# Constant products of TensorE in the bank of its next call, at 13 waits of a two-layer quantised FFN kernel

## The chip, the core and the metric

The kernel runs on one core of a Trainium2 chip. The metric is the device time of one launch in microseconds; the times are of several launches, and one more launch was recorded by the hardware profiler.

## What is computed

The input `x` is 64 batches of 64 tokens with 512 features. Two layers follow each other, each added to its input. In both, a token's batch picks a 64x64 matrix from a table (8 subjects in the first, 200 conditions in the second), which mixes the tokens of that batch; then comes a feed-forward block whose weights are rounded to -1, 0, 1 and whose activations are rounded to 8 bits per token.

```
x = x + ffn0(cond0(x))     # 512 -> 2048 -> 512: rms_norm, quantise, w1, silu, gelu, layer_norm,
                           # rms_norm, quantise, w2
x = x + ffn1(cond1(x))     # 512 -> 2048 -> 512: quantise, w_gate and w_up, silu(gate) * up,
                           # Walsh-Hadamard transform over 2048, quantise, w_down
weight_quant(w) = clip(round(w / mean|w|), -1, 1) * mean|w|
```

## The kernel before

**Tiles.** The 4096 rows are 32 tiles of 128 rows (two batches each). A tile goes through some 30 steps on five engines, and up to nine tiles are in flight. In call names, the first index is the tile where a tile is named: `cond1` of tile 0 is "x1 of tile 0" by the name of its bank.

**Weights.** Five weight matrices of 4 MB are loaded in four chunks each while the first tiles start. Each chunk is measured (`magnitude`), scaled by the matrix's mean (`total_of` on TensorE, `mean_of` on VectorE), rounded, clipped to three values, turned by TensorE (`turn_weight`, eight 128x128 transposes into one PSUM bank, twice a chunk, so 40 calls numbered `weight 0` to `weight 39`), and placed in its SBUF tile by VectorE (`place`, L1329), which counts up the semaphore `w_ready`, in the order of the numbers.

**Order.** Every engine has its order written out by hand: `step(u, i)` is one period, in which a call for tile `i - k` stands behind `if has(u, i - k)`; the first twelve periods are unrolled with plain numbers, ten more pairs run in a hardware loop, and `finish()` lists what remains of tiles 24 to 31. Engines run in order and wait on counting semaphores.

**PSUM.** All eight banks are shared by many uses (the table `BANKS`). Before TensorE writes a bank, `bank_free(what, part, u, tile)` (L1882) makes it wait until the use before it in that bank has been read.

**Steps that the prediction speaks of.** Line numbers are those of the profile of before.
- First layer: `cond0` (TensorE, L1908, one 128x512 product in f32, which shows as two instructions), `keep_x0` (ScalarE, L916, empties the bank and raises `xc0_ready`), `turn_x0` (L1914), `take_x0` (ScalarE, L934), `up1` (four products of four matmuls, L1926), `scale_up1` (VectorE, L1409), `silu_h` and `gelu_h` (ScalarE), `centre` and `norm` (VectorE, L1419, L1429) with `rstd_h` on GpSimd (L612) between them, `round_h` (ScalarE, L961), `turn_h` (L1914), `take_h` (ScalarE, L968), `second` (L1991), `residual1` (VectorE, L1447, raises `x1_ready`).
- Second layer: `cond1` (L1943, f32), `gate` and `up2` (L1926), `turn_inter`, `had128` (L1979), four `butterfly` stages and `amax_y` (VectorE, L1389, L1390, L1497), `round_y` (ScalarE, L1025), `turn_y` (L1914), `take_y` (ScalarE, L1009, raises `hq1_ready`), `down` (a bias product, L2014, and 16 matmuls, L1991), `residual2` (VectorE, L1509, raises `y_ready`), `store_y` (SyncE).

VectorE ends its list like this, so that the residual of tile 30 stands behind all butterflies of tile 31:

```
butterfly2(0, 31)
butterfly3(0, 31)
butterfly4(0, 31)
amax_y(0, 31)
residual2(0, 30)
residual2(0, 31)
```

In period 6, on the same engine, `place(DOWN, 1, 0)`, the placing of `weight 34` and the 35th in all, stands just ahead of `residual1` of tile 0.

Of the kernel before, what the change touches and what calls it, by code (L numbers as in the profile page):

```python
# [13 lines left out]
P = 128  # L14
# [9 lines left out]
def adaln_ffn_kernel(  # L24
# [40 lines left out]
    def done(u, tile, per, k=None):  # L65

        return u * (2 * per) + (per * tile + (per if k is None else k))

    def first(u, tile):

        return isinstance(u, int) and u == 0 and tile == 0
# [9 lines left out]
    with ExitStack() as ctx:  # L81
        def sb(name, shape, dt=F32):
            return ctx.enter_context(nc.sbuf_tensor(name, shape, dt))
# [18 lines left out]
        ident = sb("ident", [P, P])  # L102
        ident_16 = sb("ident_16", [P, P], F16)
        had = sb("had", [P, P])
        ones = sb("ones", [P, P])
# [17 lines left out]
        x1 = [sb(f"x1_{n}", [P, D]) for n in range(2)]  # L123
# [97 lines left out]
        def bank(what, part=0):  # L221

            return next(psum_bank for psum_bank, users in zip(banks, BANKS) if (what, part) in [user[:2] for user in users])

        def user_before(users, what, part, u, tile):

            at = [user[:2] for user in users].index((what, part))
            if isinstance(u, int):
                now, found, step_end = (tile + users[at][2], at), None, (LOOP_TO, 0)
                if now >= step_end:  # L230
                    last = LAST_SQUARES if users is SQUARES else next(last for last in LAST_USERS if (what, part, tile) in last)
                    n = last.index((what, part, tile))
                    if n:
                        return last[n - 1]
                    now = step_end
                for n, (before, part_before, lag) in enumerate(users):
                    if before in ONCE:
                        tile_before = 0
                    else:
                        tile_before = min(now[0] - lag - (n >= now[1]), TILES - 1)  # L240
                    then = (tile_before + lag, n)
                    if tile_before >= 0 and then < now and (found is None or then > found[0]):
                        found = then, before, part_before, tile_before
                return found[1:] if found else (None, 0, 0)
            for back in range(1, len(users) + 1):
                before, part_before, lag = users[(at - back) % len(users)]
                if before not in ONCE:
                    return before, part_before, tile + users[at][2] - lag + (at - back) // len(users)
# [91 lines left out]
        def issued(table, engine, parts):  # L340

            return max((n + 1 for n, part in enumerate(table[engine]) if part in parts), default=0)

        def turned(k, n):

            return 2 * (CHUNKS * k + n) + 2
# [9 lines left out]
        def ternary(k, n):  # L356

            return raw_part(k, n).bitcast(F16).rearrange("p (h a c) -> p h a c", h=2, a=2)[:, :, 0, :]
# [1479 lines left out]
        def _(pe):  # L1838

            pe.wait_ge(one_hot_made, 2)  # L1840
            for n in range(PER_TILE):
                nc.tensor.matmul(banks[0][n * C:(n + 1) * C, 0:TILES], bias_table[:, :], one_hot[:, n::PER_TILE],
                                 start=True, stop=True).then_inc(bias_summed, 1)
# [2 lines left out]

            def total_of(k):

                for engine in ("act", "dve"):
                    if issued(MAGNITUDES, engine, [(k, n) for n in range(CHUNKS)]):  # L1850
                        pe.wait_ge(w_abs[engine], issued(MAGNITUDES, engine, [(k, n) for n in range(CHUNKS)]))
                bank_free("total", k, 0, 0)
                nc.tensor.matmul(bank("total", k)[:, 0:CHUNKS], ones[:, :], wsum[:, k, :], start=True, stop=True)\
                    .then_inc(w_total, 1)

            def turn_weight(k, n, h):

                by_rows = weights[k][2]
                m = CHUNKS * k + n
                pe.wait_ge(w_clipped, m + 1)  # L1860
                bank_free("weight", 2 * m + h, 0, 0)
                for b in range(8):

                    at = (2 * h + b % 2) * D + b // 2 * P if by_rows else (8 * h + b) * P
                    last = nc.tensor.transpose(bank("weight", 2 * m + h)[:, :].bitcast(F16)[:, b * P:(b + 1) * P],
                                               ternary(k, n)[:, at // (2 * D), at % (2 * D):at % (2 * D) + P], ident_16[:, :])
                last.then_inc(w_turned, 1)
# [14 lines left out]
            def bank_free(what, part, u, tile):  # L1882

                users = next(users for users in BANKS if (what, part) in [user[:2] for user in users])
                before, part_before, tile_before = user_before(users, what, part, u, tile)
                if before == "sums":
                    pe.wait_ge(sums_made, 2)
                elif before == "weight":
                    pe.wait_ge(w_ready, part_before + 1)
                elif before == "total":  # L1890
                    pe.wait_ge(mean_steps, 2 * part_before + 1)
                elif before == "had" and part_before < 2:
                    pe.wait_ge(low_ready, done(u, tile_before, 2, part_before + 1))
                elif before == "had":
                    pe.wait_ge(fly_done, done(u, tile_before, 10, 2 * (part_before - 1)))
                elif before:
                    read, per = READ[before]
                    if isinstance(read, list):
                        pe.wait_ge(read[part_before], done(u, tile_before, 1))
                    else:  # L1900
                        pe.wait_ge(read, done(u, tile_before, per, part_before + 1))

            def cond0(u, tile):
                par = tile % 2
                pe.wait_ge(x_loaded[par], (u + tile // 2 + 1) * 16)
                pe.wait_ge(cw0_loaded[par], (u + tile // 2 + 1) * 32)
                bank_free("x0", 0, u, tile)
                nc.tensor.matmul(bank("x0")[:, :], cw0[par][:, :], x_sb[par][:, :], start=True, stop=True)\  # L1908
                    .then_inc(cond0_done, 1)
# [13 lines left out]
            def product(dst, x_t, w_t, n, product_sem):  # L1923

                for k in range(KD):
                    last = nc.tensor.matmul(dst[:, :], x_t[:, k, :], w_t[:, k, n * D:(n + 1) * D],  # L1926
                                            start=(k == 0), stop=(k == KD - 1))
                last.then_inc(product_sem, 1)

            def up1(u, tile, n):  # L1930
                if first(u, tile):
                    pe.wait_ge(w_ready, turned(W1, n))
                if n == 0:
                    pe.wait_ge(xq0_ready, done(u, tile, 1))
                bank_free("up1", n, u, tile)
                product(bank("up1", n), xq0_t, w1_t, n, up1_done)

            def cond1(u, tile):
                par = tile % 2
                pe.wait_ge(cw1_loaded[par], (u + tile // 2 + 1) * 32)  # L1940
                pe.wait_ge(x1_ready, done(u, tile, 1))
                bank_free("x1", 0, u, tile)
                nc.tensor.matmul(bank("x1")[:, :], cw1[par][:, :], x1_of(u, tile)[:, :], start=True, stop=True)\  # L1943
                    .then_inc(cond1_done, 1)
# [36 lines left out]
                last.then_inc(had_done, 1)  # L1981

            def turn_h(u, tile, n):
                pe.wait_ge(hr_ready, done(u, tile, 1))
                bank_free("h", n, u, tile)
                turn(bank("h", n)[:, :].bitcast(F16), low(hid_of(u, tile)), 8 * n, 8, ident_16, ht0_done)
# [14 lines left out]
                partial(bank("second"), hq0_t, w2_t, n, ffn0_done)  # L2001

            def turn_y(u, tile, n):
                pe.wait_ge(yr_ready, done(u, tile, 1))
                bank_free("y", n, u, tile)
                turn(bank("y", n)[:, :].bitcast(F16), low(fly1), 8 * n, 8, ident_16, ht1_done)

            def down(u, tile, n):
                if n == 0 and first(u, tile):
                    pe.wait_ge(sums_made, 2)  # L2010
                pe.wait_ge(hq1_ready, done(u, tile, 2, n // 2 + 1))
                if n == 0:
                    bank_free("down", 0, u, tile)
                    nc.tensor.matmul(bank("down")[:, :], sum_factors[:, :], sum_rows[:, :], start=True, stop=False)  # L2014
                partial(bank("down"), hq1_t, down_t, n, ffn1_done)
# [415 lines left out]
```

## Time and profile before

| | us |
|---|---|
| median of 3 runs | 1031.92 (1031.52 to 1032.08) |
| the profiled execution, its own time | 1029.96 |
| its span, first to last instruction | 1028.1 |
| TensorE busy | 924.9 (90%) |
| VectorE busy | 919.9 (89%) |
| ScalarE busy | 928.1 (90%) |
| GpSimd busy | 431.9 (42%) |
| mean granted TensorE clock | 0.977 |

Busy times are of the whole span. The granted clock is 1.00 at 2.4 GHz and 0.50 at 1.2 GHz. The profiled execution took 1.96 us less than the median of the runs, and 1.86 us of its time lie outside the span.

### The profile page before, as it was taken

The page shows a single profiled execution, that of the slowest core. Times are in us where ns is not written, and L with a number is a line of the kernel's source. Part 1 is how long each engine was busy: PE and PEld are TensorE (multiplying, and loading weights), DVE is VectorE, ACT ScalarE, POOL GpSimd, SP SyncE. Part 2 cuts the span into 40 slices and gives each one's busy share as a digit, 9 for nine tenths or more (in the row PEclk, how much of TensorE's full clock was granted, in tenths as well). Part 3 has the DMA queues.
Part 4 walks back from the last instruction along what each step waited for, and adds up shares of the span by engine and source line. Part 5 has one row for each costly group of instructions (what it writes and reads, how often), then busy time and mean ns, then how long its engine had stood idle before and what let it go on. Part 6 is the DMA issues. An engine that isn't in the chain of part 4 may idle for free. (4 is left out here: it accounts for less than half of the span.)

```text
span 1028.1 us, 19417 instructions
## 1 busy us (share of the span) xinstructions
PE 924.9 (90%) x5788; PEld 549.2 (53%) x5886; DVE 919.9 (89%) x965; ACT 928.1 (90%) x1073; POOL 431.9 (42%) x814
## 2 busy tenths in 40 slices
PE   1557699999999999999999999999999999998994
PEld 0434455555555555555555555555555555555562
DVE  2988889999999999999999999999999999999874
ACT  6888879999999999999999999999999999999752
POOL 0023344444445545544454545545544453443310
PEclk9977899999999999999999999999999999999997
DMA  9791000100111111101001111111101010000000
GB/s 358 257 400 33 24 11 23 34 23 24 35 34 34 33 33 33 33 23 32 32 13 33 33 33 33 33 33 33 33 22 32 14 46 23 22 23 24 11 11 21
DMA packets 32495, 52.33 MB, mean 51 GB/s; under 512 B 12228, under 2 KB 12484, under 8 KB 31044
## 3 DMA queue, kind: packets, MB, share of 16 engines
q1 hardware_dynamic: 32452, 51.79, 14.7%
q8 instruction: 23, 0.38, 0.2%
q14 instruction: 20, 0.16, 0.0%
HBM read 43.39 MB, written 8.39 MB: 50 GB/s over the span
## 5 line engine op out<-in xcount | busy, mean ns | idle before, releaser
L1926 PE MATMUL pB<-gate_up_t,xq_t 128*128 128x512 bf16 x993 | 235.2, 379 | 2.3 <-ACT arena L999 0.5
L1926 PEld LDWEIGHTS pB<-gate_up_t,xq_t 128*128 128x128 bf16 x1024 | 98.7, 98 | 114.2 <-ACT arena L999 0.9
L1926 PE MATMUL pB<-w_t,xq_t 128*128 128x512 bf16 x505 | 132.9, 386 | 17.5 <-ACT arena L990 10.9
L1914 PE MATMUL pB<-ident,arena 128*128 128x128 f16 (+1 forms) x1520 | 132.5, 239 | 12.5 <-ACT arena L1025 9.5
L1914 PEld LDWEIGHTS pB<-ident,arena 128*128 128x128 f16 (+1 forms) x1520 | 120.7, 113 | 33.0 <-ACT arena L1025 11.1
L1979 PE MATMUL pB<-had,arena 128*128 128x128 f32 x1024 | 133.4, 278 | 1.2 <-ACT arena L999 0.7
L1979 PEld LDWEIGHTS pB<-had,arena 128*128 128x128 f32 x1024 | 125.1, 192 | 14.7 <-ACT arena L990 5.0
L1991 PE MATMUL pB<-down_t,arena 128*128 128x512 bf16 x481 | 125.6, 385 | 2.2 <-issue 0.8
L1991 PE MATMUL pB<-w_t,hq_t 128*128 128x512 bf16 x483 | 120.1, 380 | 4.1 <-ACT hq_t L968 1.4
L1389 DVE TENSOR_TENSOR arena<-arena 128x1024 f32<-128x1024 f32 x96 | 117.3, 1222 | 3.6 <-PE pB L1914 0.8
L1390 DVE TENSOR_TENSOR arena<-arena 128x1024 f32<-128x1024 f32 x96 | 116.7, 1216 | 0.0
L1409 DVE SCALAR_TENSOR_TENSOR arena<-pB,col,b_rows 128x512 f32<-128x512 f32 x124 | 91.9, 741 | 3.2 <-PE pB L1926 3.2
L1926 PEld LDWEIGHTS pB<-w_t,xq_t 128*128 128x128 bf16 x512 | 48.0, 99 | 85.3 <-ACT arena L990 24.5
L990 ACT ACTIVATE arena<-pB,col 128x512 f32<-128x512 f32 x128 | 83.8, 682 | 10.0 <-PE pB L1926 9.6
L1467 DVE TENSOR_TENSOR arena<-arena,pB 128x512 f32<-128x512 f32 x128 | 83.3, 678 | 9.2 <-PE pB L1926 5.6
L569 POOL TENSOR_SCALAR col<-col 128x1 f32<-128x1 f32 x32 | 15.6, 487 | 176.2 <-ACT scratch L922 176.0
L999 ACT ACTIVATE arena<-pB 128x512 f32<-128x512 f32 x128 | 77.7, 608 | 7.3 <-PE pB L1914 7.3
L1991 PEld LDWEIGHTS pB<-w_t,hq_t 128*128 128x128 bf16 x512 | 46.4, 98 | 66.1 <-ACT hq_t L968 19.5
L961 ACT ACTIVATE arena<-arena,col 128x2048 f32<-128x2048 f32 x31 | 62.1, 2004 | 19.8 <-POOL col L637 19.7
L1009 ACT ACTIVATE arena<-pB,powers 128x1024 bf16<-128x1024 f16 x64 | 71.0, 1115 | 9.1 <-PE pB L1914 9.1
L1429 DVE SCALAR_TENSOR_TENSOR arena<-arena,col,lnb_rows 128x2048 f32<-128x2048 f32 x31 | 72.9, 2352 | 4.2 <-POOL col L612 1.2
L1991 PEld LDWEIGHTS pB<-down_t,arena 128*128 128x128 bf16 x512 | 48.0, 99 | 49.0 <-issue 10.5
(129 smaller groups left out, 1848.7 us busy)
## 6 DMA issues: line engine op xcount, KB each, us to landing
x<-in_x_dram SPq DMA_DIRECT2D x32, 256.0 KB, 2.7
xb<-in_x_dram SPq DMA_DIRECT2D x32, 256.0 KB, 2.6
out_dram<-arena SPq DMA_DIRECT2D x32, 256.0 KB, 2.0
gate_up_t<-in_L_ffn_w_dram SPq DMA_DIRECT2D x4, 1024.0 KB, 8.8
arena<-in_L_ffn_w_dram SPq DMA_DIRECT2D x4, 1024.0 KB, 13.2
arena<-in_L_ffn_w_gate_dram SPq DMA_DIRECT2D x4, 1024.0 KB, 19.4
arena<-in_L_ffn_w_up_dram SPq DMA_DIRECT2D x4, 1024.0 KB, 8.0
arena<-in_L_ffn_w_down_dram SPq DMA_DIRECT2D x4, 1024.0 KB, 10.0
```

What stands on the lines that cost most here:

```text
L990: nc.scalar.activation(inter[:, n * D:(n + 1) * D], bank("gate", n)[:, :], ACT.Silu, scale=c("dg", tile % 2)).then_inc(silu1_ready, 1)
L999: nc.scalar.activation(inter_t[:, 4 * n:4 * n + 4, :].rearrange("p h t -> p (h t)"), bank("inter", n)[:, :], ACT.Copy).then_inc(it_ready[n ...
L1009: nc.scalar.activation(hq1_t[:, 8 * n:8 * n + 8, :].rearrange("p k t -> p (k t)"), bank("y", n)[:, :].bitcast(F16), ACT.Relu, scale=-1.0, ...
L1389: nc.vector.tensor_tensor(s, a, b, ALU.add).then_inc(fly_done, 1)
L1390: nc.vector.tensor_tensor(d, a, b, ALU.subtract).then_inc(fly_done, 1)
L1409: nc.vector.scalar_tensor_tensor(hid_of(u, tile)[:, cols], bank("up1", n)[:, :], c("d0", tile % 2), b1_rows[:, cols], ALU.mult, ALU.add).t ...
L1429: nc.vector.scalar_tensor_tensor(h, h, c("rstd", tile % 2), lnb_rows[:, :], ALU.mult, ALU.add)\
L1467: nc.vector.tensor_tensor(inter[:, cols], inter[:, cols], bank("up2", n)[:, :], ALU.mult)\
L1914: last = nc.tensor.transpose(dst[:, b * P:(b + 1) * P], src[:, (first + b) * P:(first + b + 1) * P], eye[:, :])
L1926: last = nc.tensor.matmul(dst[:, :], x_t[:, k, :], w_t[:, k, n * D:(n + 1) * D], start=(k == 0), stop=(k == KD - 1))
L1979: last = nc.tensor.matmul(bank("had", n)[:, b * P:(b + 1) * P], inter_t[:, 4 * n + b, :], had[:, :], start=(b == 0), stop=(b == 3), skip_g ...
L1991: last = nc.tensor.matmul(dst[:, :], x_t[:, k, :], w_t[:, k, :], start=(k == 0 and w_t is not down_t), stop=(k == KI - 1))
```

## The change

A table names 13 calls of TensorE, and for each a number of products. A new function, called first in `total_of`, `turn_weight`, `up1`, `cond1`, `turn_h`, `turn_y` and `down`, looks the call up; where it finds it, it waits for the call's bank as `bank_free` does, and multiplies `ones` by `ident` (both 128x128 in f32) into the bank's first 128 columns, so many times. The call then goes on as before, and overwrites them. No other engine's order changes.

```
+            IDLE_PRODUCTS = {("weight", 8, 0): 8, ("weight", 14, 0): 4, ("weight", 16, 0): 6, ("weight", 20, 0): 9,
+                       ("total", 3, 0): 4, ("up1", 0, 1): 6, ("weight", 29, 0): 6, ("weight", 30, 0): 8,
+                       ("h", 0, 0): 3, ("x1", 0, 0): 24, ("x1", 0, 1): 3, ("y", 0, 31): 33, ("down", 0, 31): 3}
+
+            def idle_products(what, part, u, tile):
+
+                count = IDLE_PRODUCTS.get((what, part, tile), 0) if isinstance(u, int) else 0
+                if count:
+                    bank_free(what, part, u, tile)
+                for _ in range(count):
+                    nc.tensor.matmul(bank(what, part)[:, 0:P], ones[:, :], ident[:, :], start=True, stop=True)
...
             def cond1(u, tile):
+                idle_products("x1", 0, u, tile)
                 par = tile % 2
                 pe.wait_ge(cw1_loaded[par], (u + tile // 2 + 1) * 32)
                 pe.wait_ge(x1_ready, done(u, tile, 1))
...
             def turn_y(u, tile, n):
+                idle_products("y", n, u, tile)
                 pe.wait_ge(yr_ready, done(u, tile, 1))
                 bank_free("y", n, u, tile)
...
             def down(u, tile, n):
+                if n == 0:
+                    idle_products("down", 0, u, tile)
```

What `bank_free` waits for at each place follows from `BANKS` and `LAST_USERS`:

| call | products | the bank's use before, and the wait |
|---|---|---|
| weight 8 | 8 | total of w2: `mean_steps` 3 |
| weight 14 | 4 | weight 11: `w_ready` 12 |
| weight 16 | 6 | x0 of tile 0: `xc0_ready` 1 |
| weight 20 | 9 | weight 10: `w_ready` 11 |
| total of w_up | 4 | weight 15: `w_ready` 16 |
| up1 of tile 1, part 0 | 6 | weight 23: `w_ready` 24 |
| weight 29 | 6 | x0 of tile 2: `xc0_ready` 3 |
| weight 30 | 8 | weight 27: `w_ready` 28 |
| h of tile 0 | 3 | up1 of tile 1, part 2: `pre_ready` 7 |
| x1 of tile 0 | 24 | weight 34: `w_ready` 35 |
| x1 of tile 1 | 3 | up2 of tile 0, part 1: `inter_ready` 2 |
| y of tile 31, part 0 | 33 | down of tile 30: `y_ready` 31 |
| down of tile 31 | 3 | y of tile 31, part 0: `hq1_ready` 63 |

TensorE around `cond1` of tile 0 before (`x` and `cw` are its operands; the rows above it are `turn_weight` and `up1`):

```order
L1865 MATMUL pB<-ident,arena 128x128 [waits w_ready,w_clipped]
L1865 MATMUL pB<-ident,arena 128x128 x7
L1926 MATMUL pB<-w_t,xq_t 128x512 [waits w_ready]
L1926 MATMUL pB<-w_t,xq_t 128x512 x3
L1943 MATMUL pB<-x_0,cw_0 128x512 [waits w_ready,x1_ready,cw1_loaded0]
L1914 MATMUL pB<-ident,xc 128x128 [waits w_ready,xr0_ready]
```

and the same place with the change (`ident,ones` are the products):

```order
L1867 MATMUL pB<-ident,arena 128x128 [waits w_ready,w_clipped]
L1867 MATMUL pB<-ident,arena 128x128 x7
L1941 MATMUL pB<-w_t,xq_t 128x512 [waits w_ready]
L1941 MATMUL pB<-w_t,xq_t 128x512 x3
L1916 MATMUL pB<-ident,ones 128x128 [waits w_ready]
L1916 MATMUL pB<-ident,ones 128x128 x23
L1960 MATMUL pB<-x_0,cw_0 128x512 [waits w_ready,x1_ready,cw1_loaded0]
L1929 MATMUL pB<-ident,xc 128x128 [waits w_ready,xr0_ready]
```

Twenty-four products stand ahead of the f32 product, and the wait for the bank, `w_ready`, has moved in front of the first of them.

TensorE at its end before (`turn_y` of tile 31 in two calls, then `down`):

```order
L1991 MATMUL pB<-down_t,arena 128x512 x3
L1914 MATMUL pB<-ident,arena 128x128 [waits y_ready,yr_ready]
L1914 MATMUL pB<-ident,arena 128x128 x7
L1914 MATMUL pB<-ident,arena 128x128 [waits hq1_ready,yr_ready]
L1914 MATMUL pB<-ident,arena 128x128 x7
L2014 MATMUL pB<-sum_rows,sum_factors 128x512 [waits hq1_ready]
```

and with the change:

```order
L2009 MATMUL pB<-down_t,arena 128x512 x3
L1916 MATMUL pB<-ident,ones 128x128 [waits y_ready]
L1916 MATMUL pB<-ident,ones 128x128 x32
L1929 MATMUL pB<-ident,arena 128x128 [waits y_ready,yr_ready]
L1929 MATMUL pB<-ident,arena 128x128 x7
L1929 MATMUL pB<-ident,arena 128x128 [waits hq1_ready,yr_ready]
L1929 MATMUL pB<-ident,arena 128x128 x7
L1916 MATMUL pB<-ident,ones 128x128 [waits hq1_ready]
L1916 MATMUL pB<-ident,ones 128x128 x2
L2035 MATMUL pB<-sum_rows,sum_factors 128x512 [waits hq1_ready]
```

Thirty-three products stand ahead of the first transposes, behind a wait for `y_ready` alone, and three ahead of the bias product, behind the same `hq1_ready` that it waits for.

## Rows read from the trace of the kernel before

**Rows 1.** Page, parts 1 and 2: busy time, and the granted clock in 40 slices.
```profile
PE 924.9 (90%) x5788; PEld 549.2 (53%) x5886; DVE 919.9 (89%) x965; ACT 928.1 (90%) x1073; POOL 431.9 (42%) x814
...
PEclk9977899999999999999999999999999999999997
```

**Rows 2.** Windows: us, busy per engine, granted clock third from the end; a middle tile.
```profile
410.40:436.80 26.40, 25.75 (x163) 15.29 (x165) 24.94 (x27) 25.40 (x31) 13.72 (x25) 1.00 0.10 32
```

**Rows 3.** Windows around the start of cond1 of tile 0.
```profile
106.80:111.50 4.70, 0.00 (x0) 0.00 (x0) 4.60 (x4) 4.28 (x5) 2.90 (x3) 1.00 0.00 0
112.00:118.50 6.50, 3.33 (x17) 2.14 (x17) 4.95 (x8) 4.21 (x6) 3.56 (x8) 0.50 0.15 40
118.50:119.00 0.50, 0.50 (x9) 0.50 (x7) 0.50 (x2) 0.47 (x1) 0.23 (x1) 0.74 0.00 0
```

**Rows 4.** Timeline of these (start, us, engine, line, in brackets idle before and releaser).
```profile
113.73 0.68 DVE L1329 TENSOR_SCALAR down_t<-pB 128x1024 bf16<-128x1024 f16 x1
114.33 0.74 DVE L1447 SCALAR_TENSOR_TENSOR x<-pB,col,xb 128x512 f32<-128x512 f32 x1
...
115.17 2.04 PE L1943 MATMUL pB<-x,cw 128*128 128x512 f32 x2 [8.42 <-DVE x L1447]
...
118.96 1.08 PE L1908 MATMUL pB<-x,cw 128*128 128x512 f32 x2
...
119.88 1.03 PE L1991 MATMUL pB<-w_t,hq_t 128*128 128x512 bf16 x4
```

**Rows 5.** Timeline, TensorE from cond0 of tile 3, and a later VectorE wait.
```profile
94.65 2.05 PE L1908 MATMUL pB<-x,cw 128*128 128x512 f32 x2
...
96.50 1.06 PE L1865 MATMUL pB<-ident,arena 128*128 128x128 f16 x8
...
101.92 0.69 DVE L1329 TENSOR_SCALAR down_t<-pB 128x1024 bf16<-128x1024 f16 x1 [2.29 <-PE pB L1865]
```

**Rows 6.** Windows after the last down but one.
```profile
1007.60:1009.50 1.90, 0.00 (x0) 0.00 (x0) 1.87 (x3) 0.00 (x0) 0.00 (x0) 1.00 0.00 0
1010.00:1023.00 13.00, 6.23 (x27) 3.05 (x28) 3.25 (x3) 4.12 (x3) 1.36 (x4) 0.50 0.06 21
1023.00:1023.50 0.50, 0.50 (x3) 0.23 (x2) 0.00 (x0) 0.00 (x0) 0.00 (x0) 0.71 0.00 0
```

**Rows 7.** Timeline of the last two tiles' ends.
```profile
1001.71 0.62 PE L1914 MATMUL pB<-ident,arena 128*128 128x128 f16 x8 [0.73 <-ACT arena L1025]
...
1004.15 3.40 PE L1991 MATMUL pB<-down_t,arena 128*128 128x512 bf16 x15 [0.16 <-issue]
...
1012.55 0.74 DVE L1509 SCALAR_TENSOR_TENSOR arena<-pB,col,x 128x512 f32<-128x512 f32 x1
...
1014.27 2.00 ACT L1025 ACTIVATE arena<-arena,col 128x2048 f32<-128x2048 f32 x1 [9.79 <-POOL col L693]
...
1016.33 1.89 PE L1914 MATMUL pB<-ident,arena 128*128 128x128 f16 x16 [8.77 <-ACT arena L1025]
...
1019.17 5.64 PE L1991 MATMUL pB<-down_t,arena 128*128 128x512 bf16 x16
```

**Rows 8.** Timeline, early waits, 39 to 91 us.
```profile
39.30 2.74 PE L1865 MATMUL pB<-ident,arena 128*128 128x128 f16 x24 [5.05 <-DVE arena L1359]
...
50.05 1.49 PE L1865 MATMUL pB<-ident,arena 128*128 128x128 f16 x16 [2.19 <-ACT xc L916]
...
64.26 0.75 DVE L1409 SCALAR_TENSOR_TENSOR down_t<-pB,col,b_rows 128x512 f32<-128x512 f32 x1 [1.77 <-PE pB L1926]
...
73.20 0.81 PE L1926 MATMUL pB<-w_t,xq_t 128*128 128x512 bf16 x3 [2.03 <-DVE gate_up_t L1329]
...
80.40 2.66 POOL L612 TENSOR_TENSOR col<-col,powers 128x1 f32<-128x1 f32 x1
...
84.64 1.01 PE L1865 MATMUL pB<-ident,arena 128*128 128x128 f16 x8 [1.99 <-ACT xc L916]
...
90.29 0.61 PE L1865 MATMUL pB<-ident,arena 128*128 128x128 f16 x8 [2.94 <-DVE gate_up_t L1329]
```

More of the change, by code:

```diff
@@ L1847, in total_of @@
             def total_of(k):
+                idle_products("total", k, 0, 0)
                 for engine in ("act", "dve"):
@@ L1859, in turn_weight @@
                 m = CHUNKS * k + n
+                idle_products("weight", 2 * m + h, 0, 0)
                 pe.wait_ge(w_clipped, m + 1)
@@ L1930, in up1 @@
             def up1(u, tile, n):
+                idle_products("up1", n, u, tile)
                 if first(u, tile):
@@ L1983, in turn_h @@
             def turn_h(u, tile, n):
+                idle_products("h", n, u, tile)
                 pe.wait_ge(hr_ready, done(u, tile, 1))
```

## Prediction

> **What bounds the kernel now.** I read the page first. TensorE, VectorE and ScalarE are each busy for some 90% of the span, and the granted clock is full in nearly every slice but some of the first and the last [rows 1]. Then a middle tile by windows: TensorE is busy for 25.75 of 26.40 us, ScalarE for 25.40, VectorE for 24.94, all at full clock [rows 2]. So the middle has no room, and whatever makes its start later makes its end later. What can be won lies in the first 130 us and in the last 20.
>
> Next the windows and the timeline where the products stand. From 106.8 to 111.5 us TensorE does nothing and its clock is still full; from 112.0 to 118.5 it is at 0.50, and it rises inside 118.5 to 119.0, I take 118.7 [rows 3]. In between it waits 8.42 us for `residual1` of tile 0 and starts `cond1` at 115.17 [rows 4]. At the end the clock is full until 1009.5, 0.50 from 1010 to 1023, and rises just after [rows 6]; TensorE has waited 8.77 us for `round_y` of tile 31 when it starts the last transposes at 1016.33 [rows 7]. So the slow clock is real, and the last 8.5 us of TensorE's work pay for it: first transposes to last matmul take 8.48 us there (1016.33 to 1019.17 + 5.64) and 5.84 us for tile 30 at full clock (1001.71 to 1004.15 + 3.40) [rows 7].
>
> **What one product costs.** It is f32, 128 columns. The nearest rows are `cond0`, f32 with 512 columns, a quarter of which I take: at full clock 118.96 to the next call at 119.88, 0.92 us, so **0.23** [rows 4]; at half clock 94.65 to 96.50, 1.85 us, so **0.46** [rows 5].
>
> **Where a product can run.** The wait for the bank now stands ahead of the products. They fill a wait only if the bank is free when the wait begins; where the bank's reader is itself what TensorE waits for, they run after the wait, and everything queued behind them on TensorE is late by their whole length. The question at each place is therefore when the bank comes free.
>
> At six places it is early: weight 8, 14 and 20, the total of w_up, h of tile 0, x1 of tile 1. The longest, weight 8, has 5.05 us of waiting for clips [rows 8] and 8 products, 3.7 us even at half clock. These cost nothing as long as the waits stay as long as they are; if a wait shrinks, at most one place's products, 2.1 us for the nine of weight 20 at full clock, stick out.
>
> At seven it is late.
>
> *x1 of tile 0, 24 products.* The bank needs the 35th placing, `place` of weight 34, which VectorE does at 113.73 to 114.41, right before `residual1` (114.33 to 115.07) [rows 4]. So the products start at 114.45, not at 106.8: only the last 0.7 us of the 8.42 is used. At half clock until 118.7 nine of them run (4.25 / 0.46), the other 15 at full clock take 3.4 us, end 122.1: `cond1` is 6.9 us late. In exchange what TensorE did between 115.17 and 118.7 at half clock, 3.5 us, now takes half, 1.75. Net **+5.2**. Behind it on TensorE are `turn_x0` of tile 3 and `turn_h` of tile 1, so ScalarE's next steps wait, and VectorE for those; tile 0's whole second layer hangs on it, and I see no engine that would run ahead. Bounds: +3.0 if all 24 run at full clock (5.5 us, end 119.95), +8.6 if all run at half.
>
> *y of tile 31, 33 products.* The bank was that of `down` of tile 30, read by `residual2` of tile 30, which stands behind all butterflies of tile 31: 1012.55 to 1013.29 [rows 7]. So the products start at 1013.3, at half clock, 3.0 us before the data at 1016.3. The clock rose 3.5 us after the restart at 115.17 [rows 3, 4] and 6.9 us after that at 1016.33 [rows 6, 7]. By the first the 33 products take 9.3 us (7.6 slow ones, 25.4 fast ones), by the second 11.0; I take the middle, 10.2, since nothing tells the two apart here, end 1023.5. Then the tail at full clock, 5.84, and three more products behind `take_y` in `down`, 0.7: last matmul at 1030.0 against 1024.8. **+5.2** (4.3 to 6.0). Lowest bound +2.6, if the clock were full for all 33 (7.6 us); the highest, +13.6, if it never rose (15.2 us, and then 8.48 + 1.4 for the rest), which I leave out, since under load it rose both times.
>
> The Trainium skill (TensorE: Matmul & The Clock Gate, section "Why this matters for your kernels") advises against idle gaps between bursts of matmuls, because an idle TensorE falls back to its lower clock. By that rule alone the tail would lose its slow stretch and get 2.0 us shorter instead of 5.2 us longer. The trace agrees with the rule (the clock fell once the last matmul of tile 30 was done [rows 6]), and still sets it aside here, because of when the bank is free.
>
> *Weight 16 and 29, 6 each; up1 of tile 1, 6; weight 30, 8.* The waits of 2.19, 1.99, 2.03 and 2.94 us end with the very step that frees the bank, `keep_x0` (L916) or `place` (L1329) [rows 8]. So 26 products run late: 6.0 us at full clock, 12.0 at half. Little of it reaches the path, as VectorE and ScalarE lead there. Weight 16: the placings behind it come some 2 us later, but the nine products of weight 20 and the total's four then fill the next waits, so that `up1` of tile 0 can run at full clock, and VectorE's wait for it, 1.77 us [rows 8], goes; about 0. Up1 of tile 1: `scale_up1` is 1.3 us late, and so is `centre` of tile 0; GpSimd's `rstd_h`, which took 2.66 us beside `centre` [rows 8], is then done earlier, which gives back most; +0.5. Weight 29: its placing is the last of five in VectorE's list, behind that of weight 27 on which weight 30 waits; 0. Weight 30 and h: 11 products, 2.5 us at full clock, make `turn_h` and `take_h` of tile 0 later by about 1, but TensorE, without slow stretch behind it, then catches up before VectorE waits for it at 101.92 [rows 5]; ScalarE's lateness leaves +0.2. Together **+0.7**. Bounds: -2 (only the 1.77 us wait goes), +6 (all 26 at full clock on the path).
>
> **Sum.** 0.7 + 5.2 + 5.2 = +11.1 us on the profiled execution's 1029.96: 1041.1. The median of the runs is 1.96 above that execution, so I give **1043.0** for the median. No change can be told from a measurement of this kernel within about 0.2%, 2.1 us.
>
> **Rivals.**
> 1. *Faster: the products run inside the waits and hold the clock.* This is decided by the bank: placing 35 would have to end by 109.6 (5.5 us before 115.17) and `residual2` of tile 30 by 1008.7 (7.6 us before 1016.3). Then x1 gives 1.75, the tail 2.64 - 0.7 = 2.0, `up1` of tile 0 1.8, the slow `cond0` of tile 3 0.9 [rows 4, 5]: 1031.92 - 6.5 = 1025.4. For it: every slow stretch in the rows is one that follows idleness. Against: VectorE ends these two steps 5 us too late, by an order that is not changed. The skill's rule above is this rival's mechanism. 6%.
> 2. *The lateness at x1 is made good in the middle.* A tile leaves TensorE 0.65 us without work [rows 2]; were TensorE not the engine that sets the pace, 5 us could melt over 25 tiles. Then only the tail and the 0.7 remain: 1031.92 + 5.9 = 1037.8. Against: all engines wait on tile 0 at that point, so they are late together. 12%.
> 3. *The early products count in full*: +6 in place of +0.7, 1048.3. For it: VectorE waits for TensorE at 64.26 and at 101.92 [rows 5, 8]. Against: its own list is what it works off between. 7%.
> 4. *Costs and gains cancel to within 2 us.* It needs the lowest bound of all three terms (+3.0 + 2.6 - 2 = +3.6) and more. 3%.
>
> **Numbers.** The forecast, both long places late, 72%. Its range by the bounds (the clock's moment at both places, the early sum) is 1037 to 1048; this takes in the second rival and leaves out the others, some 16%. Faster 6%, same 3%, slower 91%.
>
> **What would show it.** Products at x1 starting after 114, not at 107, and `cond1` some 7 us later with TensorE continuous before it. At the end products from about 3 us before the data of tile 31, still running when `round_y` is done, so that the last transposes wait for TensorE, and the last 16 matmuls at full clock. Between them every tile shifted by the same 5 to 6 us. The forecast is wrong if the products start when TensorE runs dry, if `residual2` of tile 30 comes earlier, or if the shift melts between 150 and 950 us.

## The result, and the profile after

The median of the changed kernel is 1044.36 us (1043.59 to 1045.12, 4 runs) against 1031.99 (1031.52 to 1032.08): the ratio is 1.0121, with a 95% interval from 1.0107 to 1.0134, so 12.4 us slower. The forecast was 1043.0, from 1037 to 1048. The profiled execution took 1045.12 us, with a span of 1043.3, 0.8 above its median; that of before stood 2.0 below. So the two profiles differ by 15.2 us, 2.8 more than the medians. One run of all those below, of the kernel with the products at x1 moved, took 1406.81 us at a mean clock of 0.659: its ratio leaves it out, its median of 12 runs counts it, and why it was so slow stays open.

The page of the changed kernel, parts 1 and 2, for [rows 1]:

```profile
PE 950.6 (91%) x6019; PEld 577.9 (55%) x6120; DVE 920.0 (88%) x965; ACT 927.9 (89%) x1073; POOL 430.9 (41%) x814
...
PEclk9988899999999999999999999999999999999998
```

TensorE is busy for 25.7 us more, the mean granted clock is a little higher (0.982 against 0.977), VectorE and ScalarE do the same work as before, and the time is longer. Where it went is read at three places, and then at the early ones.

**The start of tile 0's second layer.** Timeline of the changed kernel, for [rows 4]; L1916 are the products, L1960 is `cond1`:

```profile
119.07 0.68 DVE L1329 TENSOR_SCALAR down_t<-pB 128x1024 bf16<-128x1024 f16 x1
119.67 0.74 DVE L1447 SCALAR_TENSOR_TENSOR x<-pB,col,xb 128x512 f32<-128x512 f32 x1
119.80 7.72 PE L1916 MATMUL pB<-ident,ones 128*128 128x128 f32 x48 [9.44 <-DVE down_t L1329]
...
127.36 1.02 PE L1960 MATMUL pB<-x,cw 128*128 128x512 f32 x2
...
129.33 1.08 PE L1923 MATMUL pB<-x,cw 128*128 128x512 f32 x2
```

The 24 products (48 instructions, two to an f32 product) start 50 ns after the 35th placing ends, and while `residual1` is still at work. `cond1` could have started at about 120.5; it starts at 127.36. The wait ahead of the products, 9.44 us, is as empty as it was. The windows after it:

```profile
114.00:124.00 10.00, 4.20 (x19) 4.20 (x20) 7.66 (x8) 6.02 (x5) 6.53 (x11) 0.50 0.08 26
124.50:128.00 3.50, 3.50 (x30) 3.15 (x29) 0.00 (x0) 0.00 (x0) 0.00 (x0) 1.00 0.00 0
```

The clock had fallen at 114.0 and rose at 124.2: 4.4 of the 7.56 us of products went by at half clock.

**The middle.** `residual2` of tile 0 (L1509 before and after) in the timeline of before and of after:

```profile
173.02 0.75 DVE L1509 SCALAR_TENSOR_TENSOR arena<-pB,col,x 128x512 f32<-128x512 f32 x1 [1.10 <-issue]
```

```profile
183.88 0.75 DVE L1509 SCALAR_TENSOR_TENSOR arena<-pB,col,x 128x512 f32<-128x512 f32 x1 [1.09 <-issue]
```

Here the changed kernel is 10.86 us late; at `residual2` of tile 30 (1012.55 [rows 7], 1023.44 below) it is 10.89 late, and at none of the 29 tiles between does the lateness leave 10.86 to 10.90. Nothing is made good in the middle, and nothing is added.

**The end.** Timeline of the changed kernel, for [rows 7]:

```profile
1023.44 0.74 DVE L1509 SCALAR_TENSOR_TENSOR arena<-pB,col,x 128x512 f32<-128x512 f32 x1
...
1024.24 9.26 PE L1916 MATMUL pB<-ident,ones 128*128 128x128 f32 x66 [4.10 <-DVE arena L1509]
...
1025.16 2.00 ACT L1025 ACTIVATE arena<-arena,col 128x2048 f32<-128x2048 f32 x1 [9.79 <-POOL col L693]
1033.34 1.06 PE L1929 MATMUL pB<-ident,arena 128*128 128x128 f16 x16
...
1035.15 0.94 PE L1916 MATMUL pB<-ident,ones 128*128 128x128 f32 x6 [0.76 <-ACT arena L1009]
...
1036.56 3.40 PE L2009 MATMUL pB<-down_t,arena 128*128 128x512 bf16 x15 [0.16 <-issue]
1040.06 0.75 DVE L1509 SCALAR_TENSOR_TENSOR arena<-pB,col,x 128x512 f32<-128x512 f32 x1 [15.88 <-PE pB L2009]
```

The 33 products start when `residual2` of tile 30 is done and end at 1033.34; the data of tile 31 is there at 1027.16. The windows around them:

```profile
1020.20:1025.30 5.10, 1.06 (x9) 1.06 (x10) 3.95 (x3) 0.14 (x1) 1.30 (x4) 1.00 0.05 18
1025.40:1028.70 3.30, 3.30 (x17) 3.30 (x17) 0.00 (x0) 1.76 (x1) 0.00 (x0) 0.50 0.10 38
1028.80:1033.30 4.50, 4.50 (x42) 4.50 (x42) 0.00 (x0) 0.00 (x0) 0.00 (x0) 1.00 0.00 0
```

The clock is full when the products start, falls 1.1 us later, and is back for the last 4.5 us of them. From then on all is at full clock: first transposes to last matmul take 6.62 us (1033.34 to 1036.56 + 3.40), against 8.48 before. The last `residual2` is 15.16 late, so the end adds 4.27.

**The early places.** That leaves 5.3 us which were there before the first of these places: the 35th placing is at 119.07 instead of 113.73. Timeline of before, and then of the changed kernel, for [rows 8]:

```profile
74.04 0.75 DVE L1409 SCALAR_TENSOR_TENSOR arena<-pB,col,b_rows 128x512 f32<-128x512 f32 x1 [1.21 <-PE pB L1926]
...
88.87 3.07 DVE L1329 TENSOR_SCALAR gate_up_t<-pB 128x1024 bf16<-128x1024 f16 x5
...
92.34 0.57 ACT L934 ACTIVATE xq_t<-pB 128x512 bf16<-128x512 f16 x1
```

```profile
72.83 2.79 PE L1916 MATMUL pB<-ident,ones 128*128 128x128 f32 x12 [1.72 <-DVE gate_up_t L1329]
...
75.84 1.11 PE L1941 MATMUL pB<-w_t,xq_t 128*128 128x512 bf16 x3 [0.22 <-issue]
...
76.99 0.75 DVE L1409 SCALAR_TENSOR_TENSOR arena<-pB,col,b_rows 128x512 f32<-128x512 f32 x1 [4.21 <-PE pB L1941]
...
92.78 3.16 PE L1916 MATMUL pB<-ident,ones 128*128 128x128 f32 x16 [3.27 <-DVE gate_up_t L1329]
...
96.83 0.69 DVE L1329 TENSOR_SCALAR gate_up_t<-pB 128x1024 bf16<-128x1024 f16 x1 [2.91 <-PE pB L1867]
...
97.17 0.60 ACT L934 ACTIVATE xq_t<-pB 128x512 bf16<-128x512 f16 x1 [2.28 <-PE pB L1929]
```

At `up1` of tile 1 the six products start at 72.83, the clock falls at 73.0, and they take 3.0 us to the call's next matmuls; `scale_up1` (L1409) comes at 76.99 instead of 74.04, 2.95 late, after `scale_up1` of tile 0 had been on time (64.21 against 64.26). At weight 30 the eight start at 92.78 and the clock falls at 93.5. Two engines wait for what stands behind them. VectorE's placing of weight 30, the fifth of the row of five before, is at 96.83 after a wait of 2.91 us: the four ahead of it are 2.58 late, this one 5.57 (91.26 before). And `take_x0` of tile 2 (L934) on ScalarE is at 97.17 instead of 92.34.

### The profile page after: what moved, and what is told of

It is laid out like the page before. It is cut to its first block and busy times, and to the rows that moved or that the text cites. A ratio compares the mean times of both kernels' runs of the same rounds, so it can differ in the third digit from the quotient of the medians.

```text
span 1043.3 us, 19882 instructions
## 1 busy us (share of the span) xinstructions
PE 950.6 (91%) x6019; PEld 577.9 (55%) x6120; DVE 920.0 (88%) x965; ACT 927.9 (89%) x1073; POOL 430.9 (41%) x814
## 5 line engine op out<-in xcount | busy, mean ns | idle before, releaser
L1409 DVE SCALAR_TENSOR_TENSOR arena<-pB,col,b_rows 128x512 f32<-128x512 f32 x124 | 92.0, 742 | 6.2 <-PE pB L1941 6.2
```

The lines of the kernel that those rows point to most:

```text
L1409: nc.vector.scalar_tensor_tensor(hid_of(u, tile)[:, cols], bank("up1", n)[:, :], c("d0", tile % 2), b1_rows[:, cols], ALU.mult, ALU.add).t ...
```

## Experiments

All are made of the changed kernel by its table, or by the bank that the products go to; where only some places are named, the others have no products. Ratios are to the kernel before, run on the same chip.

**Which places cost.** The 13 places in three groups and the early group of four:

```
# six free places
IDLE_PRODUCTS = {("weight", 8, 0): 8, ("weight", 14, 0): 4, ("weight", 20, 0): 9,
                 ("total", 3, 0): 4, ("h", 0, 0): 3, ("x1", 0, 1): 3}
# only x1
IDLE_PRODUCTS = {("x1", 0, 0): 24}
# only the end
IDLE_PRODUCTS = {("y", 0, 31): 33, ("down", 0, 31): 3}
# only the early four
IDLE_PRODUCTS = {("weight", 16, 0): 6, ("up1", 0, 1): 6, ("weight", 29, 0): 6, ("weight", 30, 0): 8}
```

> Only the six places whose bank comes free early keep their products (weight 8, 14 and 20, the total of w_up, h of tile 0, x1 of tile 1: 33 products); the other seven are without. Theory A (a product costs where it stands behind a bank that comes free late, and nothing where it fills a wait): 1030.5 to 1032.5 us, so no change or up to 1.5 us faster where the clock is held. Rival B (every product costs TensorE time wherever it stands, 12.4 us for 117): 33 x 0.106 = +3.5, 1035.5 us.

Measured: 1029.59 us, ratio 0.9983 (0.9972 to 0.9994), 1.8 us faster. (The six have 31 products, not 33: Rival B stands at +3.3.) Theory A holds, and these places do more than cost nothing. Timeline of this kernel:

```profile
53.34 3.20 PE L1914 MATMUL pB<-ident,ones 128*128 128x128 f32 x18
...
59.87 1.03 PE L1939 MATMUL pB<-w_t,xq_t 128*128 128x512 bf16 x4
...
60.93 0.75 DVE L1409 SCALAR_TENSOR_TENSOR down_t<-pB,col,b_rows 128x512 f32<-128x512 f32 x1
```

In this execution the nine products of weight 20 fill the wait from 53.34, the clock is full from 55.4, `up1` of tile 0 runs at full clock, and VectorE's `scale_up1` follows its own work with no wait, where it had waited 1.77 us for TensorE [rows 8]: 60.93 instead of 64.26.

> Only the 24 products at x1 of tile 0, in its own bank. Theory A: they start at about 114.4 us, behind the 35th placing, end at about 122, and the run is 5 us slower: 1037 us (1036 to 1038.5), with every later tile shifted by as much. Rival B: 24 x 0.106 = +2.5, 1034.5 us. Rival C (lateness at tile 0 is made good in the middle): under +1.5, 1032 to 1033.5 us.

Measured: 1036.00 us, ratio 1.0045 (1.0031 to 1.0058), +4.6 us. In this execution `cond1` starts at 120.82 against 115.17, and tile 0's `residual2` is 4.34 late, tile 30's 4.56. Theory A; Rival C falls, as its +1.5 lies below the interval (+3.2 to +6.0), and so does Rival B's +2.5.

> Only the 33 products at y of tile 31 and the 3 at down of tile 31. Theory A: nothing moves before 1013 us; the products start behind residual2 of tile 30 at 1013.3, take 9 to 11 us, and the last 16 matmuls run at full clock: +4 to +6, 1036 to 1038 us. Rival B: 36 x 0.106 = +3.8, 1035.8 us. Were the products early and the clock held, 2 us faster, 1030 us.

Measured: 1035.07 us, ratio 1.0035 (1.0023 to 1.0046), +3.6 us, a little under what I expected. Between A and B it does not decide; it does rule out that the products run early and hold the clock. In its profile the products take 9.10 us, as in that of the change, and in the same way: at full clock at first, at half from 1015.8 to 1019.2, then at full.

> Only the four early places whose bank comes free late (weight 16 and 29, up1 of tile 1, weight 30: 26 products). By the profile of the changed kernel they are the term that I had too small: +0.7 in the sum, +5 in that execution. Theory A: their products run after the wait and most of them reach the path through VectorE and ScalarE: +3 to +6, 1035 to 1038 us. If my sum was right and the lateness before tile 0's x1 comes from elsewhere (from the six free places or the loads): 0 to +1, 1032 to 1033 us.

Measured: 1035.26 us, ratio 1.0036 (1.0024 to 1.0049), +3.7 us. The early term is real, and it is these four places.

The four groups together give -1.8 + 4.6 + 3.6 + 3.7 = +10.1 us, of the 12.4 that the change costs.

**Which of the early four.** One place each, in its own bank:

```
IDLE_PRODUCTS = {("up1", 0, 1): 6}       # only up1
IDLE_PRODUCTS = {("weight", 30, 0): 8}   # only weight 30
```

> Only the 6 products at up1 of tile 1, part 0, in their own bank. In the profile of the changed kernel VectorE's scale_up1 after them comes 2.95 us late, and 2.58 us of that reach ScalarE's square_v of tile 0. If this place carries most of the early loss: +2 to +3 us, 1033 to 1034 us. By my sum: +0.5 us. If weight 30 and the others carry it: under +1 us.

Measured: 1033.98 us, ratio 1.0013 (1.0001 to 1.0024), +1.3 us. The interval, +0.1 to +2.5, takes in both my +0.5 and the +2 that the profile of the change suggested, so this does not decide between them. In this execution the products ran at full clock:

```profile
73.62 1.60 PE L1914 MATMUL pB<-ident,ones 128*128 128x128 f32 x12 [1.72 <-DVE gate_up_t L1329]
75.28 0.81 PE L1939 MATMUL pB<-w_t,xq_t 128*128 128x512 bf16 x3
```

They take 1.66 us to the next call, and the placing behind them (weight 24), set against before, loses 1.36 us on the one ahead of them; in the profile of the change the clock fell into them, and the same six took 3.0.

> Only the 8 products at weight 30, in its own bank. By my sum, with h of tile 0, +0.2 us. If their whole length (1.8 us at full clock, up to 3 across a fall of the clock) reaches the path through turn_x0, turn_h and ScalarE: +2 to +3 us. With +1.5 for up1 of tile 1 this would account for the 3.7 us of the four early places.

Measured: 1034.64 us, ratio 1.0023 (1.0013 to 1.0034), +2.4 us. With `up1` this makes 3.7, which is what the four cost together, each figure to some 1.2 us either way; so weight 16 and weight 29 cost nothing that shows in the medians. At weight 29 the profile of the change agrees: the placing is no later than the three ahead of it. At weight 16 it does not: in the profile of the four, set against before, the placing of weight 16 loses 2.7 us on the one ahead of it, and 1.0 of that is left at the placing of weight 21; the products of weight 20 that I had counted on to set this off are not in that kernel. Timeline of the kernel with weight 30 alone:

```profile
91.24 3.79 PE L1914 MATMUL pB<-ident,ones 128*128 128x128 f32 x16 [4.08 <-DVE gate_up_t L1329]
...
94.82 1.06 PE L1867 MATMUL pB<-ident,arena 128*128 128x128 f16 x8
...
96.30 0.60 ACT L934 ACTIVATE xq_t<-pB 128x512 bf16<-128x512 f16 x1 [2.79 <-PE pB L1927]
```

Eight products take 3.58 us here, at half clock: they stand behind a wait of 4.08 us, in which the clock had fallen at 89.3. ScalarE's `take_x0` of tile 2 waits for the `turn_x0` behind them 2.79 us.

**The bank alone.** The same products, in a bank that is free when the wait begins: that of a later call of TensorE, whose user before has been read. The order of the calls and the counts stay.

```
+            MOVED = {("weight", 16, 0): ("weight", 17, 0), ("up1", 0, 1): ("weight", 26, 0),
+                     ("weight", 29, 0): ("up1", 3, 1), ("weight", 30, 0): ("second", 0, 0),
+                     ("x1", 0, 0): ("x0_t", 0, 3), ("y", 0, 31): ("second", 0, 31),
+                     ("down", 0, 31): ("second", 0, 31)}
...
+                to, to_part, to_tile = MOVED.get((what, part, tile), (what, part, tile))
                 if count:
-                    bank_free(what, part, u, tile)
+                    bank_free(to, to_part, u, to_tile)
                 for _ in range(count):
-                    nc.tensor.matmul(bank(what, part)[:, 0:P], ones[:, :], ident[:, :], start=True, stop=True)
+                    nc.tensor.matmul(bank(to, to_part)[:, 0:P], ones[:, :], ident[:, :], start=True, stop=True)
```

> Only the 24 products at x1 of tile 0, but in the bank of turn_x0 of tile 3, free since the placing of weight 32 at 102.6 us. Theory A (the late bank is what costs): they run from 106.8 to about 112.4 us inside the wait, cond1 starts when it did, and what follows it runs at full clock: -1 to -2 us against before. Rival B (24 products cost TensorE time wherever they stand): as slow as in their own bank, +4 to +5 us. A third way: the clock falls before the data comes all the same, 0.

Measured: 1032.03 us, ratio 0.9991 (0.9977 to 1.0005). The +4.6 us are gone, so Rival B falls at this place, but the gain that Theory A names does not show. The third way it is:

```profile
107.36 5.52 PE L1917 MATMUL pB<-ident,ones 128*128 128x128 f32 x48
...
115.95 1.74 PE L1961 MATMUL pB<-x,cw 128*128 128x512 f32 x2 [3.07 <-DVE x L1447]
```

```profile
112.90:115.90 3.00, 0.00 (x0) 0.00 (x0) 3.00 (x5) 1.01 (x3) 2.14 (x7) 1.00 0.00 0
116.30:119.60 3.30, 3.30 (x21) 2.05 (x20) 1.88 (x4) 3.15 (x4) 1.09 (x2) 0.50 0.28 84
```

The products end 3.07 us before `residual1` is done; TensorE is idle again, the clock falls at 116.3, just after `cond1` has started, and stays low until 119.7.

> Only the products at y and down of tile 31, but in the bank of second, which has no later use. Theory A: the 33 run from 1007.6 to about 1015.3 us, before the data at 1016.3, and the clock stays full: the tail gets 2.6 us shorter less what the three products at down stick out, -1.2 to -2.6 us against before. Rival B: +3.5 us as in their own bank.

Measured: 1030.41 us, ratio 0.9980 (0.9968 to 0.9992), -2.1 us. Theory A; 36 products that cost 3.6 us in one bank win 2.1 in another.

> Only the four early places (weight 16 and 29, up1 of tile 1, weight 30: 26 products), in banks that are free when the wait begins. Theory A: the +3.7 us that they cost in their own banks goes, and -0.5 to -2 us is left from a clock held at full. Rival B (26 products cost wherever they stand): +3 to +4 us.

Measured: 1031.45 us, ratio 0.9995 (0.9986 to 1.0004). The +3.7 us are gone; a gain on top is not shown.

> All 117 products of the change, the seven late places moved to banks that are free when the wait begins. Theory A: everything that was lost comes back and the held clock is left as gain: -1.75 of the six free places, -1 to -2 at x1, -1.2 to -2.6 at the end, -0.5 to -2 for the early four, in all -4 to -7 us against before, about 1025.5 us. Rival B (117 products cost by their number): +12 us as in the change.

Measured: 1027.14 us, ratio 0.9947 (0.9929 to 0.9965), 5.5 us faster than before, and so faster than both kernels. Its end, in the timeline:

```profile
1006.67 7.53 PE L1917 MATMUL pB<-ident,ones 128*128 128x128 f32 x66
...
1015.60 1.07 PE L1930 MATMUL pB<-ident,arena 128*128 128x128 f16 x16 [1.40 <-ACT arena L1025]
...
1018.05 3.40 PE L2010 MATMUL pB<-down_t,arena 128*128 128x512 bf16 x15 [0.16 <-issue]
```

The 33 products end 1.40 us before the data, and what follows runs at full clock: 5.85 us from first transposes to last matmul. Set against the profile of before, this execution is 0.70 us ahead at `residual2` of tile 0, 0.72 at that of tile 30 and 3.36 at that of tile 31: what it wins, it wins in the main at the end. The gain at `up1` of tile 0 that the kernel with the six free places had is absent here:

```profile
56.26 0.62 PE L1867 MATMUL pB<-ident,arena 128*128 128x128 f16 x8 [1.91 <-DVE arena L1359]
...
63.37 0.75 DVE L1409 SCALAR_TENSOR_TENSOR down_t<-pB,col,b_rows 128x512 f32<-128x512 f32 x1 [1.77 <-PE pB L1942]
```

The nine products of weight 20 run at full clock here, from 52.12, and TensorE then stands idle for 1.91 us ahead of the next transposes; the clock falls at 57.6, and VectorE waits 1.77 us for `up1`, as before the change.

> The kernel with all late places moved to free banks, but with 42 products at x1 of tile 0 instead of 24, and none at down of tile 31. With 24 the products there ended 4.8 us before cond1, the clock fell in between, and cond1 ran at half clock. Theory A: 42 products take 9.7 of the 10.3 us of that wait, the clock stays full (-1.75 us), and the three products at down no longer stand behind take_y (-0.7 us): 2 to 2.5 us faster than with 24, 7 to 8 us faster than before. If holding the clock at x1 is worth nothing on the path: -0.7 us against the moved kernel, -6 against before.

```
-  ("x1", 0, 0): 24, ... ("down", 0, 31): 3
+  ("x1", 0, 0): 42
```

Measured: 1026.99 us, ratio 0.9946 (0.9934 to 0.9958): the same as with 24, so the expected further 2 us do not show in the median. In its profile the held clock is there:

```profile
106.58 9.54 PE L1917 MATMUL pB<-ident,ones 128*128 128x128 f32 x84
...
114.33 0.74 DVE L1447 SCALAR_TENSOR_TENSOR x<-pB,col,xb 128x512 f32<-128x512 f32 x1
...
115.96 1.02 PE L1961 MATMUL pB<-x,cw 128*128 128x512 f32 x2
```

`cond1` takes 1.02 us at full clock, against 2.04 with 24 products. It starts 1.83 us later than there (114.13), and by tile 0's `residual2` only 0.25 us of that are left, so holding the clock gave back 1.6. It started later for two reasons. `residual1` is 1.05 us later than with 24 products (114.33 against 113.28), and 0.83 of that was there at the placing of weight 23, at 72 us, in code that the two kernels share. And the products run past it: `residual1` is done at 115.07, `cond1` started 0.10 us after that in the kernel before [rows 4], here 0.89; 42 are some three too many. Nor do the three products at `down` cost what I expected: without them the end takes 5.85 us, as with them, since TensorE waits there for `take_y` all the same. How much each of these takes from the median stays open: the runs of either kernel spread over 3 us.

## Why the prediction was right, and where a term was wrong

- *The bank comes free late at seven places, so their products run after the wait.* Shown: 119.80 behind 119.07 + 0.68, 1024.24 behind 1023.44 + 0.74, and by the moved banks, which take all of the loss away with the same products.
- *x1 of tile 0, +5.2.* Measured +4.6 alone, and 10.86 - 5.34 = 5.5 in the profile. The products took 7.56 us where the sum had 7.65, at half clock for 4.4 us where it had 4.25.
- *The end, +5.2.* Measured +3.6 alone, and 4.27 in the profile. The products took 9.1 us, where I took 10.2, the middle between two moments for the clock's rise. That is near the shorter of the two, 9.3, but by luck: I had the clock at half when the products start. It was full, fell 1.1 us later and came back 3.4 us after that.
- *The early places, +0.7: the term that was mis-sized.* Alone the four cost +3.7, 5.3 in the profile. Two steps of it failed. At `up1` of tile 1 I let `rstd_h` give back most of the lateness; of the 2.95 us of `scale_up1`, 2.58 reached `square_v` (88.12 against 85.54). At weight 30 I had TensorE catch up before VectorE needs it at 101.92. But the last of the five placings is that of weight 30 and not, as I had it, of weight 29, so VectorE needs TensorE there, and waited 2.91 us. It did catch up in part (3.60 late at 105.52, the placing that was at 101.92), but ScalarE, whose lateness I had put at +0.2, did not: 4.83 late at `take_x0` of tile 2, 5.28 at `keep_x0` of tile 3 (111.98 against 106.70), and VectorE then waits for it. Both times I also took full clock where the profile of the change shows half. The third rival, with +6 for this term, comes near to what that execution did.
- *The six free places, 0.* Measured -1.8: the gain that weight 20 brings to `up1` of tile 0 I had counted at weight 16 and set off against that place's cost. With both in the kernel the profile of the change bears this out: `scale_up1` of tile 0 is on time.
- *Rigid shift.* Shown tile by tile, by 10.9 us where I had 5 to 6, as 5.3 of the early places are in it; the second rival is out. *Faster by filling the waits*: out for this kernel, by the point that the rival named, 119.07 and 1023.44 being too late; it is what the kernel with moved banks does. The Trainium skill's advice against idle gaps between bursts of matmuls (TensorE: Matmul & The Clock Gate, section "Why this matters for your kernels") is borne out there, at 0.9947; here its condition was not met, as 9.44 us ahead of the products at `x1` stayed idle.

That 11.1 lies so near 12.4 is in part luck: alone, the terms of +5.2, +5.2, +0.7 and 0 measured +4.6, +3.6, +3.7 and -1.8, and the 3.0 that the early places had too little were set off by the others, which it had 4.0 too high together.

By the groups the sum is +10.1 us and the median +12.4. The remaining 2.3 are not attributed: the clock's falls move from execution to execution, as below, and the groups were measured apart. Part of it may be that two groups meet. The six places alone have `scale_up1` of tile 0 at 60.93, 3.3 us early, and the change has it at 64.21, as its late products of weight 16 stand ahead of those of weight 20. So the -1.8 may not be in the change at all; that is read from one execution of each, and not shown.

## What to carry to other kernels

Before filling an engine's wait with work, ask for every resource of the filler when it comes free, above all where the engine waits for the step that frees it. A filler that shares the waiting call's own buffer inherits that call's wait, and then stands between the data and the call. Given a buffer that is free when the wait begins, the same filler cost nothing and won 0.5%. Its length has to fit as well: at x1, 24 products ended 4.80 us before the data and the clock fell, and 42 ran some 0.8 us past it.

## What the runs showed of the chip that I had not expected

- The clock also falls while TensorE is busy, soon after a wait: in the changed kernel at 73.0, 0.2 us after it had started again from a wait of 1.72 us, at 93.5, 0.7 us after one of 3.27, and at 1025.3, 1.1 us after one of 4.10. Work that comes at the end of a wait is then what runs slowly.
- In code that no kernel changed, the clock's falls differ between executions. In the kernel with only the end moved it was low from 965.5 to 968.9, where before's was full, and its tile 29 came 1.7 us later against before than its tile 28. The spread of the runs, 3 us in some kernels and 5 in the kernel before, may come from that, but is not traced run by run: on one chip the runs of the kernel before with the highest mean clock (0.980) were its shortest, on the two others they were not. The Trainium skill (TensorE: Matmul & The Clock Gate, section "What's actually happening") says of the start of a kernel that the number of slow matmuls differs between runs of the same kernel; these traces show the like in the middle, between executions of kernels that share the code.
